# Swapping position and category inside the partitions of a one-hot chunk

## What was changed

Within a chunk of 128 partitions, partition p used to hold position p % 16 and category p // 16 of the chunk; now it holds position p // 8 and category p % 8. The broadcast load of 16 rows of z had the 8 repeats as its outer dimension and the 16 rows as its inner one; now the 16 rows are outside and the 8 repeats (of stride 0) inside. The selection matrix is built in the same order, the weights are permuted on the host, and the category of each partition is computed as (p & 7) + 8 * group, from two iotas and an integer AND followed by an add, where it was one iota, a shift and a cast.

```diff
--- before.py
+++ after.py
@@ -94,7 +94,8 @@
         w1_lo = sb("w1_lo", [P, CHUNKS, HD1], F32R)
         dense_w = sb("dense_w", [P, DENSE_CHUNKS, HD2])
         cat_index = sb("cat_index", [P, CGROUPS], I32)
-        cat_shifted = sb("cat_shifted", [P, CGROUPS], I32)
+        cat_first = sb("cat_first", [P, CGROUPS], I32)
+        cat_low = sb("cat_low", [P, CGROUPS], I32)
         cats = sb("cats", [P, CGROUPS])
         vectors = sb("vectors", [P, 5, BN_COLS])
         wout = sb("wout", [P, M2])
@@ -110,8 +111,8 @@
         z_exact = sb("z_exact", [P, TB], BF16)
 
 
-        pick_index = sb("pick_index", [P, CG, NG], I32)
-        pick = sb("pick", [P, CG, NG], BF16)
+        pick_index = sb("pick_index", [P, NG, CG], I32)
+        pick = sb("pick", [P, NG, CG], BF16)
         onehot = sb("onehot", [P, SLOTS, TB], F32R)
         h1 = sb("h1", [P, M1, TB])
         x = [sb(f"x{i}", [P, M2, TB]) for i in range(BLOCKS + 1)]
@@ -186,8 +187,8 @@
                              ).then_inc(w1_in[i], 16)
 
             def load_z_wide(g):
-                sp.dma_start(z_wide[:, g - 1, :], z_t[g * NG:(g + 1) * NG, :].partition_broadcast(CG)
-                             ).then_inc(z_wide_in[g - 1], 16)
+                rows = z_t[g * NG:(g + 1) * NG, :].unsqueeze(1).broadcast_to((NG, CG, TB))
+                sp.dma_start(z_wide[:, g - 1, :], rows).then_inc(z_wide_in[g - 1], 16)
 
             sp.dma_start(z_rows[:, :], z_t[:NG, :]).then_inc(z_in, 16)
             for i in range(len(W1_LOADS)):
@@ -206,10 +207,12 @@
 
         def gpsimd_program(pool):
 
-            nc.gpsimd.iota(cat_index[:, :], [[P, CGROUPS]], base=0,
+            nc.gpsimd.iota(cat_index[:, :], [[0, CGROUPS]], base=0,
                            channel_multiplier=1).then_inc(cat_index_set, 1)
-
-            nc.gpsimd.iota(pick_index[:, :, :], [[0, CG], [1, NG]], base=0,
+            nc.gpsimd.iota(cat_first[:, :], [[CG, CGROUPS]], base=0,
+                           channel_multiplier=0).then_inc(cat_index_set, 1)
+
+            nc.gpsimd.iota(pick_index[:, :, :], [[1, NG], [0, CG]], base=0,
                            channel_multiplier=-1).then_inc(pick_index_set, 1)
 
             nc.gpsimd.memset(z_exact[:, :], 0.0).then_inc(z_cleared, 1)
@@ -292,10 +295,10 @@
                 nc.tensor.matmul(fc1_ps[M1 - 1][:, :], one_w, one_rows, start=True, stop=True)
             pe.wait_ge(pick_ready, 1)
             pe.wait_ge(z_exact_ready, 1)
-            nc.tensor.matmul(odd_ps[1][:, :half], pick[:, :, :].rearrange("n c g -> n (c g)"),
+            nc.tensor.matmul(odd_ps[1][:, :half], pick[:, :, :].rearrange("n g c -> n (g c)"),
                              z_exact[:, :half], start=True, stop=True).then_inc(z_spread, 1)
             pe.wait_ge(z_exact_ready, 2)
-            nc.tensor.matmul(z_ps[:, :], pick[:, :, :].rearrange("n c g -> n (c g)"),
+            nc.tensor.matmul(z_ps[:, :], pick[:, :, :].rearrange("n g c -> n (g c)"),
                              z_exact[:, :], start=True, stop=True).then_inc(z_spread, 1)
             fill(5)
             for k in range(HALVED):
@@ -455,10 +458,12 @@
 
 
             dve.wait_ge(cat_index_set, 1)
-            nc.vector.tensor_scalar(cat_shifted[:, :], cat_index[:, :], NG.bit_length() - 1, None,
-                                    ALU.logical_shift_right).then_inc(cat_step, 1)
+            nc.vector.tensor_scalar(cat_low[:, :], cat_index[:, :], CG - 1, None,
+                                    ALU.bitwise_and).then_inc(cat_step, 1)
             dve.wait_ge(cat_step, 1)
-            nc.vector.tensor_copy(cats[:, :], cat_shifted[:, :]).then_inc(cat_step, 1)
+            dve.wait_ge(cat_index_set, 2)
+            nc.vector.tensor_tensor(cats[:, :], cat_low[:, :], cat_first[:, :],
+                                    ALU.add).then_inc(cat_step, 1)
 
             dve.wait_ge(pick_index_set, 1)
             nc.vector.tensor_scalar(pick[:, :, :], pick_index[:, :, :], 0, None,
@@ -545,7 +550,7 @@
         return np.concatenate(parts, axis=1)
 
 
-    w1 = get("w1").T.reshape(GROUPS, NG, CGROUPS, CG, HD1).transpose(0, 2, 3, 1, 4)
+    w1 = get("w1").T.reshape(GROUPS, NG, CGROUPS, CG, HD1).transpose(0, 2, 1, 3, 4)
     chunks = w1.reshape(CHUNKS, P, HD1)
     dense = [get("w2").T.reshape(M1, P, HD2)]
     for i in range(BLOCKS):
```

## The program it belongs to

```python
oh = jax.nn.one_hot(z, C, dtype=jnp.float32).reshape(B, N * C)   # B, N, C = 4096, 48, 48
x = relu(_bn(oh @ w1.T + b1, ...))                               # 2304 -> 512
x = relu(_bn(x @ w2.T + b2, ...))                                # 512 -> 256
for i in range(2):
    r = x
    h = relu(_bn(x @ rw1[i].T + rb1[i], ...))                    # 256 -> 256
    h = _bn(h @ rw2[i].T + rb2[i], ...)
    x = relu(h + r)
return (x @ wout.T + bout).reshape(-1)
```

## The kernel as it stood

| | |
|---|---|
| time, median of 3 runs | 64.53 us (63.8 to 65.05) |
| profiled execution: its time / span of the slowest core | 63.68 us / 62.1 us |
| spans of the eight cores | 61.3 to 62.1 us |
| granted TensorE clock, every core | 1.0 |
| TensorE (PE) busy | 59.5 us, 96% |
| VectorE (DVE) busy | 28.9 us, 47% |
| ScalarE (ACT) busy | 26.7 us, 43% |
| DMA packets | 3337, 6.93 MB |
| first VectorE wait for `z_wide` on the slowest core | 0.8 us |

### Profiler output for the unedited kernel

How to read it: one execution, slowest core, us unless ns; L and a number is a source line. 1 busy time by engine, 2 the same in 40 slices (tenths; PEclk the granted TensorE clock), 3 DMA queues, 4 the chain that set the end, 5 groups by cost and what they waited for, 6 DMA issues and landing times.

```text
span 62.1 us, 778 instructions; the slowest of 8 cores (61.3 to 62.1 us)
## 1 busy us (share of the span) xinstructions
PE 59.5 (96%) x280; PEld 48.2 (78%) x280; DVE 28.9 (47%) x70; ACT 26.7 (43%) x50; POOL 1.0 (2%) x7
## 2 busy tenths in 40 slices
PE   5999999999999999999999999999999999999980
PEld 1347888888888888888888888888888888888950
DVE  3459897754999789997300000000000055401871
ACT  5424641606980298300000556314066624853851
POOL 6000000000000000000000000000000000000000
DMA  0498858999699999741000000000000000000000
GB/s 0 98 240 169 294 145 289 238 223 390 203 260 191 354 417 396 325 180 42 0 0 0 0 0 0 0 0 0 0 0 11 0 0 0 0 0 0 0 0 1
DMA packets 3337, 6.93 MB, mean 112 GB/s; under 512 B 628, under 2 KB 630, under 8 KB 3206
## 3 DMA queue, kind: packets, MB, share of 16 engines
q1 hardware_dynamic: 3332, 6.89, 39.0%
q10 hardware_dynamic: 2, 0.00, 0.0%
HBM read 6.89 MB, written 0.00 MB: 111 GB/s over the span
## 4 chain that ended last, share of the span: by engine, by line
PE 95%; ACT 1%; issue 0%; ACTq 0%
PE fc_ps L220 54%; PE fc_ps L268 14%; PE even_ps L268 11%; PE odd_ps L268 6%; PE fc_ps L292 4%; PE fc_ps L225 2%; PE odd_ps L280 1%; PE fc_ps L280 1%; ACT y_row L393 1%; PE fc_ps L287 1%; PE even_ps L298 1%; PE odd_ps L295 0%; ACTq L391 0%
## 5 line engine op out<-in xcount | busy, mean ns | idle before, releaser
L220 PE MATMUL fc_ps<-onehot,w_hi 128*128 128x512 f32 x72 | 21.9, 400 | 0.1
L220 PE MATMUL fc_ps<-onehot,w_lo 128*128 128x512 f32 x72 | 21.4, 392 | 0.0
L220 PEld LDWEIGHTS fc_ps<-onehot,w_hi 128*128 128x128 f32 x72 | 13.6, 191 | 3.4 <-DVE onehot L406 0.5
L220 PEld LDWEIGHTS fc_ps<-onehot,w_lo 128*128 128x128 f32 x72 | 13.7, 190 | 3.1
L425 DVE TENSOR_TENSOR w_lo<-w_raw,w_hi 128x512 fp32r<-128x512 f32 (+1 forms) x21 | 12.5, 608 | 3.0 <-ACT w_hi L357 2.3
L357 ACT ACTIVATE w_hi<-w_raw 128x512 fp32r<-128x512 f32 x15 | 9.5, 633 | 8.1 <-DMA w_raw<-w_t 7.8
L491 DVE SCALAR_TENSOR_TENSOR presum<-even_ps,bn_scale,x 128x256 f32<-128x256 f32 x4 | 1.8, 483 | 23.5 <-PE even_ps L268 23.5
L343 ACT ACTIVATE h<-fc_ps,bn_shift,bn_scale 128x512 f32<-128x512 f32 x4 | 3.1, 780 | 8.2 <-PE fc_ps L220 8.2
L417 DVE TENSOR_SCALAR onehot<-z_wide,cats 128x512 fp32r<-128x512 int32 x12 | 5.7, 478 | 0.8 <-DMA z_wide<-z_t 0.8
L386 ACT ACTIVATE x<-presum,bn_shift 128x256 f32<-128x256 f32 (+1 forms) x8 | 3.5, 479 | 3.2 <-DVE presum L491 3.2
L268 PE MATMUL fc_ps<-x,dense_w 128*128 128x256 f32 x16 | 3.8, 379 | 0.0
(11 more groups left out here) (57 smaller groups left out, 34.3 us busy)
## 6 DMA issues: line engine op xcount, KB each, us to landing
w_raw<-w_t SPq DMA_DIRECT2D x18, 256.0 KB, 10.0
dense_w<-dense_t SPq DMA_DIRECT2D x1, 1536.0 KB, 14.0
z_wide<-z_t SPq DMA_DIRECT2D x2, 256.0 KB
vectors<-bn_vectors SPq DMA_DIRECT2D x1, 35.0 KB, 11.0
z_rows<-z_t SPq DMA_DIRECT2D x1, 32.0 KB, 1.7
wout<-wout_t SPq DMA_DIRECT2D x1, 1.0 KB, 10.7
bout_sb<-bout SPq DMA_DIRECT2D x1, 0.0 KB
y<-y_row SPq DMA_DIRECT2D x1, 0.5 KB
```

Source lines behind the costliest of these rows:

```text
L220: return nc.tensor.matmul(fc1_ps[m][:, :], w[:, k, cols], onehot[:, k % SLOTS, :], start=first, stop=last)
```

## On the chip

The edit cost 1.0% of the run time.

| | before | after |
|---|---|---|
| time, median | 64.64 us (15 runs) | 64.78 us (15 runs) |
| ratio, after to before | | 1.0104, 95% interval 1.0066 to 1.0143 |
| profiled execution: time / slowest span | 63.68 / 62.1 us | 64.69 / 63.2 us |
| spans of the eight cores | 61.3 to 62.1 us | 61.9 to 63.2 us |
| granted TensorE clock, every core | 1.0 | 1.0 |

The two medians hold disturbed executions as well; the ratio leaves them out. The kernel became slower by 1.0%, about 0.67 us (0.0104 x 64.64).

What follows compares the result with a forecast made beforehand. The prediction took TensorE, through the first layer's 144 products, to bound the kernel where the change acts. It summed 64.53 + 0.0 us, less perhaps 0.1 us, to 64.4 us, range 63.6 to 65.3 us.

Steps and rivals of the forecast that it cites:

- what bounds the kernel: First layer, 4.84 us to 38.54 us: TensorE's 144 products form one piece of the chain, 33.70 us, and everything after waits.
- the start: Before the first product: an iota of about 0.1 us and an add fit VectorE's 0.74 us idle; first product doesn't move.
- the broadcast load: Chunk 6's load and the weights behind it: may land 1 us or so sooner, shortening ScalarE and VectorE waits, not TensorE's chain.
- The rival told in the prediction: First broadcast load takes twice its 2.65 us, TensorE stalls 1.4 us, giving 65.9 us; slower by over 2% had chance 0.07.
- the time in hand taken from it: Before TensorE needs chunk 6 at 16.41 us: 1.9 us for its one-hot, about 1.25 us for the first split.
- the selection matrix, the one-hot tiles and the products keep their shapes: Tiles and TensorE products: shapes unchanged, the weights' layout changed on the host only; 0.0 us in the sum.

## Looking back

### Why the prediction was wrong: the products have a price that depends on where their tile lies

**The main cause.** The change made the kernel 1.0% slower (ratio 1.0104, 1.0066 to 1.0143), and, as far as the runs resolve it (to about 0.3%), the whole loss comes from the 32 bytes by which its additional small tile moved the one-hot tile, the operand that all 144 first-layer products stream. With the tile at byte 148160 of a partition a product starts every 228.8 to 229.0 ns; at byte 148192 it starts every 233.2 to 233.6 ns, on all eight cores, at a granted clock of 1.0. That is 4.5 ns x 144 = 0.65 us, against a measured 0.0104 x 64.64 = 0.67 us. With the changed kernel's additional tile allotted behind all others, so that every other tile had its old place, the distance was 228.7 to 229.0 ns and the ratio 0.9992 (0.9954 to 1.0031). With the kernel before left as it was but for 32 unused bytes ahead of the one-hot tile, the distance was 233.2 to 233.6 ns. In the runs with unused bytes the tiles behind the one-hot tile moved too, but the first layer's products read none of them.

**Right: what bounds the kernel.** The prediction said that the 144 products are one unbroken piece of the chain and that everything behind hangs on their end. That is why 4.5 ns a product arrived in the time almost undiminished.

**Right: the start.** It said that another iota and an add fit into VectorE's wait for the DMA of z. After the change VectorE still waited at least 0.59 us for it on every core (1.06 us where it came last), the add took 0.17 us, and on the core followed here the copies of z started at 2.60 us before and after.

**Right that it is off the path, wrong that it may come sooner: the broadcast load.** It said that a more even spread could bring the first load and the weights behind it forward by about 1 us, off the path. The first one-hot tile made from the load started at 12.96 us in the mean of the cores before and at 12.90 us after. The weights behind it came later, not sooner: ScalarE began to split the first chunk behind the load at 13.77 us in the mean after 13.29 us, and the last chunk at 24.80 us after 23.26 us. The same delay of the last chunk, to 24.76 us, shows in the run with the new order and all tiles in their old places. It stayed off the path, because TensorE starts the last three chunks only at 32 us or later. There was no gain to be hidden, and with all tiles in their old places the new order of the load was worth nothing measurable (0.9992, 0.9954 to 1.0031). The rival told in the prediction, that reading one row eight times in succession makes the load take twice as long and stalls TensorE for 1.4 us, did not happen either. One count in the prediction is a slip: from 16.41 us to 38.54 us there are twelve chunks of 1.84 us and not eleven. The 16.41 us, and the time in hand taken from it, are right.

**Wrong: "the selection matrix, the one-hot tiles and the products keep their shapes".** This is the step that failed. The shapes did stay, but from that the prediction took the price of a product as unchanged: 0.0 us in the sum, where the runs show +0.65 us. The diff showed one more tile in the list of allocations, ahead of the one-hot tile, and the prediction counted tiles by what instructions do with them and not by what they do to the addresses behind them. The 64.4 us forecast were 0.1 us below the kernel before; the time moved up by 0.67 us. That the median of 64.78 us lies within the stated 63.6 to 65.3 us is the width of that range and no merit of the mechanism.

**What the first guess at the rule missed.** That a start on a multiple of 64 bytes would restore the pace was refuted: at byte 148224 the distance is 232.2 to 233.5 ns in either order of the partitions (232.2 to 232.5 ns on twelve of the sixteen profiled cores, 233.3 to 233.5 ns on the other four; why is open). The five places tried, told by the rest of their address modulo 256:

| first byte of the one-hot tile | modulo 256 | ns from product to product |
|---|---|---|
| 148160 | 192 | 228.7 to 229.0 |
| 148192 | 224 | 233.2 to 233.6 |
| 148224 | 0 | 232.2 to 233.5 |
| 148288 | 64 | 233.2 to 233.3 |
| 148416 | 192 | 228.8 to 229.2 |

The two fast places are 256 bytes apart, and a place 128 bytes from each of them is slow, so a rule on 64 or 128 bytes doesn't fit and one on 256 bytes does. With two fast places, a longer period isn't excluded. Both halves of the weights start 128 past a multiple of 256 (bytes 53376 and 90240) in every run. Whether it is the place of the one-hot tile by itself that counts, or its distance from the weights, stays open, and so does the mechanism; moving the weights wasn't tried. The places at byte 148288 and byte 148416 were each timed once, with eight cores that agree.

**What the times of the slow places leave open.** At byte 148224 the distance asks for 3.5 ns x 144 = 0.5 us, 0.8%; the ratios were 1.0032 (1.0000 to 1.0064) with the new order of the partitions, less than that, and 1.0048 (1.0005 to 1.0090) with the old. At byte 148192 in the old order the ratio was 1.0242 (1.0161 to 1.0324) from three executions, where the changed kernel has 1.0104 at the same byte. The time is that of the slowest of eight cores, and late weights in the first 12 us move it too, by more than the place does in single executions. With the tile 128 bytes further one core lost 2.40 us to a single wait, and its granted clock was 0.50 for the 2.6 us behind it. The distance between products is the same on all cores to a few tenths of a nanosecond and is the measure that settles the cause.

**How much a product takes beyond its columns.** At a granted clock of 1.0 the products here, in fp32r with a weight load for each, start every 228.8 ns in the good places and every 233.3 ns in the bad. The Trainium skill, "TensorE: Matmul & The Clock Gate", section "Wait — 56ns, not 53.3ns?", puts back-to-back matmuls at a warm clock at the columns divided by 2.4 GHz plus about 2.5 ns, and gives 215.7 ns as measured for 512 columns. The traces differ from it, and the measurement decides: the amount above the columns' own time isn't the same at every place of the streamed tile.

All five places of the one-hot tile are multiples of 4 bytes, the products ran at each of them, and they differ in speed by 2%. The Trainium skill, "SBUF — State Buffer", section "Operand start alignment", asks of an operand that it starts at a multiple of its element size, and says of this rule that it is about legality and not about speed. The runs agree with that: a legal place can still be a slow one.

### What to carry to other kernels

When a kernel is bound by one long row of matmuls, read the list of allocations in a diff as carefully as the instructions: a tile of 24 bytes ahead of the streamed operand cost 1.0% here, while everything that the change was about cost nothing measurable. To see it, compare the distance between starts of the same product in a stretch without waits, on the same core, before and after; if it differs on every core at the same granted clock, put the old places back (a new tile goes to the end of the list) before blaming the instructions. Do the same before crediting them: an edit can also move a tile to a better place. And a change of a DMA's shape is to be timed with the places of all tiles held fixed, else the experiment measures two things.

### What the runs showed of the hardware that was not expected

A 128x128 by 128x512 fp32r product with its weight load started every 228.7 to 229.2 ns with the streamed tile at two places 256 bytes apart, and every 232.2 to 233.6 ns at the three other places tried between them, at the same granted clock of 1.0 and with the DMA engines idle or busy. The dense layers' matmuls (float32, 256 columns) took 3.45 us for 16 records before and after, though their streamed tiles had moved by the same 32 bytes.

After a wait of 2.40 us a core's granted clock was 0.50 for the next 2.6 us, and its products started 0.43 us apart or more.
